# f and g of the last stage from unsplit fp32 values, on two column groups of the array

**Profile.** The page is one execution under the profiler, slowest core; times in us unless marked ns, Lnnn a source line. Parts: engine busy times, 40 slices in busy tenths (PEclk is TensorE's granted clock), DMA queues, the critical chain, the costliest instruction groups (busy, mean ns, idle before and its releaser), DMA issues.

```text
span 3048.8 us, 76805 instructions
## 1 busy us (share of the span) xinstructions
PE 2970.1 (97%) x32412; PEld 1390.8 (46%) x32412; DVE 2781.9 (91%) x2013; ACT 2719.1 (89%) x3445; POOL 434.0 (14%) x581
## 2 busy tenths in 40 slices
PE   7998999999999999999999999999999999998999
PEld 6887333333333333333333333333333333335887
DVE  5664899999999999999999999999999999997654
ACT  5555899999999999999999999999999999993444
POOL 2222011111111111111111111111111111113220
PEclk9999999999999999999999999999999999998999
DMA  8887522342234223422342234223422334224432
GB/s 301 300 314 281 168 49 52 53 124 54 51 53 125 55 50 53 123 52 55 53 123 53 53 53 123 52 55 53 123 52 55 53 59 112 55 48 151 152 92 74
DMA packets 144221, 301.77 MB, mean 99 GB/s; under 512 B 19576, under 2 KB 116304, under 8 KB 142864
## 3 DMA queue, kind: packets, MB, share of 16 engines
q1 hardware_dynamic: 119472, 207.72, 19.9%
q0 software_dynamic: 24416, 89.28, 17.9%
HBM read 117.43 MB, written 103.80 MB: 73 GB/s over the span
## 4 chain that ended last, share of the span: by engine, by line
ACT 47%; issue 23%; PE 10%; DVE 8%; DMA 1%; POOL 0%; SPq 0%; ACTq 0%; DVEq 0%
ACT b_prob L1453 46%; DVE b_other L1294 4%; DVE b_total L1294 3%; PE c_bank L263 2%; PE c_bank L264 2%; PE c_bank L265 2%; DVE b_total L1290 1%; DMA b_total<-b_prob 1%; PE b_scores L1264 1%; PE c_bank L883 1%; PE c_bank L839 1%; PE b_scores L1235 1%; PE b_out L1245 1%; PE c_bank L871 0%; DMA b_k_st<-k_scratch 0%
## 5 line engine op out<-in xcount | busy, mean ns | idle before, releaser
L1453 ACT ACTIVATE b_prob<-b_scores 128x448 f32<-128x448 f32 (+1 forms) x2800 | 2380.5, 918 | 21.4 <-PE b_scores L1235 17.1
L1245 PE MATMUL b_out<-b_prob,b_v_st 128*32 128x448 f32 x11200 | 1342.3, 551 | 0.8 <-ACT b_att L1300 0.6
L1235 PE MATMUL b_scores<-b_q_st,b_k_st 32*128 32x448 f32 x16800 | 1237.0, 395 | 16.2 <-DMA b_k_st<-k_scratch 11.7
L1235 PEld LDWEIGHTS b_scores<-b_q_st,b_k_st 32*128 32x128 f32 x16800 | 695.3, 183 | 1057.8 <-ACT b_prob L1453 930.2
L1294 DVE TENSOR_TENSOR b_other<-b_other,b_prob 128x1792 f32<-128x1792 f32 x560 | 1131.2, 2020 | 6.2 <-DVE b_total L1294 0.5
L1294 DVE TENSOR_TENSOR b_total<-b_total,b_prob 128x1792 f32<-128x1792 f32 x560 | 1127.4, 2013 | 0.2 <-ACT b_prob L1453 0.2
L1245 PEld LDWEIGHTS b_out<-b_prob,b_v_st 128*32 128x32 f32 x11200 | 227.4, 108 | 438.8 <-issue 428.4
L1586 POOL DMA_DIRECT2D b_total<-b_prob x55 | 46.6, 848 | 1188.6 <-ACT b_prob L1453 1095.4
L939 ACT ACTIVATE c_fg<-c_bank,c_bias_fg 32x448 f32<-32x448 f32 x56 | 35.1, 626 | 121.1 <-PE c_bank L265 120.3
L599 DVE SCALAR_TENSOR_TENSOR a_parts<-a_bank,a_parts 128x448 fp32r<-128x448 f32 x112 | 69.8, 623 | 63.6 <-ACT a_parts L496 63.6
L1290 DVE TENSOR_TENSOR b_total<-b_prob 128x1792 f32<-128x1792 f32 x56 | 112.9, 2016 | 15.2 <-ACT b_prob L1453 15.2
(11 more groups left out here) (145 smaller groups left out, 2054.8 us busy)
## 6 DMA issues: line engine op xcount, KB each, us to landing
b_total<-b_other POOLq DMA_DIRECT2D x55, 896.0 KB, 6.9
q_scratch<-a_parts SPq DMA_DIRECT2D x56, 448.0 KB, 6.9
k_scratch<-a_parts SPq DMA_DIRECT2D x56, 448.0 KB, 7.1
b_q_st<-q_scratch SPq DMA_DIRECT2D x56, 448.0 KB, 3.4
b_total<-b_prob POOLq DMA_DIRECT2D x55, 448.0 KB, 6.6
a_x_in<-in_x SPq DMA_DIRECT2D x28, 448.0 KB, 7.3
xT_scratch<-a_xT SPq DMA_DIRECT2D x4, 3136.0 KB, 10.3
att_scratch<-b_att SPq DMA_DIRECT2D x56, 224.0 KB, 1.9
```

Source lines behind the costliest of these rows:

```text
L1235: last = nc.tensor.matmul(scores[:, bank_of(side, h), 0:CW], k_st[g][ks][rows, cols], q_st[rows, slot, qs, :], start=n == 0, stop=n == len ...
L1245: last = nc.tensor.matmul(out_ps[h * HD:(h + 1) * HD, 0:CW], v_st[g][:, kt, h * HD:(h + 1) * HD], prob[:, ring, h, :], start=kt == 0, stop ...
L1453: nc.scalar.activation(prob[0:m, n % RING, to, :], scores[0:m, of, 0:CW], ACT.Exp, bias=-SHIFT) \
```

**Starting point.**

- median of three runs: 3046.8 us (3045.51 to 3047.97)
- profiled execution, its own time: 3050.84 us
- its span in the trace: 3048.8 us
- PE busy: 2970.1 us (97%)
- PE weight loads busy: 1390.8 us (46%)
- VectorE busy: 2781.9 us (91%)
- ScalarE busy: 2719.1 us (89%)
- GpSimd busy: 434.0 us (14%)
- last stage, 2800 to 2850 us: PE, VectorE, ScalarE busy: 48.52, 38.52, 25.12 us
- last stage, 2850 to 2900 us: PE, VectorE, ScalarE busy: 50.00, 29.99, 21.78 us
- last stage, 2950 to 3000 us: PE, VectorE, ScalarE busy: 48.91, 27.15, 23.11 us

**Task.**

```python
def _L1_conv_ref(x, Wf, bf, Wg, bg, Wh, bh):      # Wf, Wg: 256 x 32; Wh: 256 x 256
    f = jnp.einsum('bhwc,ck->bhwk', x, Wf) + bf
    g = jnp.einsum('bhwc,ck->bhwk', x, Wg) + bg
    h = jnp.einsum('bhwc,co->bhwo', x, Wh) + bh
    scores = jnp.einsum('bhik,bhjk->bhij', f, g)
    attn = jax.nn.sigmoid(scores)
    return jnp.einsum('bhij,bhjo->bhio', attn, h)

x = x + _L0_conv_ref(_gn(x), L0_conv_w_qkv, L0_conv_w_proj)
x = x + _L1_conv_ref(_gn(x), L1_conv_Wf, ...)     # _gn: group norm, 32 groups
```

**Modification.** f and g are computed by unsplit fp32 matmuls from `yn` and `w_all` in place of three fp32r passes from the split values. A chunk's 448 tokens are taken as two halves of 224. The first half writes partitions 0 to 63 of the PSUM bank (columns 0 to 63 of the array), the second partitions 64 to 127; for each of the two halves of the channels the two matmuls are issued one after the other. ScalarE copies f and g out in four pieces of 32 x 224 in place of two of 32 x 448, and the bias is loaded to 128 partitions with four transfers in place of two. f_g waits for the norm in place of the split, the split is waited for in h_rows, and the norm that overwrites `yn` waits for f_g.

```diff
--- before.py
+++ after.py
@@ -673,7 +673,7 @@
     INVERT_FIRST, INVERT_SECOND, STORE_LAST = 10, 12, 13
 
 
-    ROW, ROWS, QUADS = 64, 8, 2
+    ROW, ROWS, QUADS, HALF = 64, 8, 2, CW // 2
     early = Region(nc, "c_", EARLY, GAP)
     gap = Region(nc, "c_", GAP, LATE)
     late = Region(nc, "c_", LATE, B_RESULTS)
@@ -711,7 +711,7 @@
     w_all = late("w_all", [P, CH, FG + C])
     w_high = late("w_high", [P, CH, FG + C], F32R)
     w_low = late("w_low", [P, CH, FG + C], F32R)
-    bias_fg = late("bias_fg", [2 * CK, 1])
+    bias_fg = late("bias_fg", [4 * CK, 1])
     bias_h = late("bias_h", [P, 2, C])
 
     wp_loaded, w_loaded = sem("wp_loaded"), sem("w_loaded")
@@ -778,8 +778,10 @@
             sp.dma_start(w_all[:, :, 0:CK], Wf.rearrange("(h p) n -> p h n", p=P)).then_inc(w_loaded, 16)
             sp.dma_start(w_all[:, :, CK:FG], Wg.rearrange("(h p) n -> p h n", p=P)).then_inc(w_loaded, 16)
             sp.dma_start(w_all[:, :, FG:], Wh.rearrange("(h p) n -> p h n", p=P)).then_inc(w_loaded, 16)
-            sp.dma_start(bias_fg[0:CK], bf.rearrange("(p a) -> p a", a=1)).then_inc(w_loaded, 16)
-            sp.dma_start(bias_fg[CK:], bg.rearrange("(p a) -> p a", a=1)).then_inc(w_loaded, 16)
+            for half in range(2):
+                for j, of in enumerate((bf, bg)):
+                    sp.dma_start(bias_fg[(2 * half + j) * CK:(2 * half + j + 1) * CK],
+                                 of.rearrange("(p a) -> p a", a=1)).then_inc(w_loaded, 16)
             for e in range(2):
                 sp.dma_start(bias_h[:, e, :], bh.rearrange("(a n) -> a n", a=1).broadcast_to([P, C])) \
                     .then_inc(w_loaded, 16)
@@ -842,15 +844,17 @@
             last.then_inc(y_added, 1)
 
         def f_g(n):
+            pe.wait_ge(normed, START + CH * (n + 1))
+            pe.wait_ge(fg_read, START + 4 * n)
+            for ch in range(CH):
+                for half in range(2):
+                    last = nc.tensor.matmul(bank_fg[half * 2 * CK:(half + 1) * 2 * CK, 0:HALF], w_all[:, ch, 0:FG],
+                                            yn[:, n % 2, ch, half * ROWS // 2:(half + 1) * ROWS // 2, :],
+                                            start=ch == 0, stop=ch == CH - 1)
+            last.then_inc(fg_done, 1)
+
+        def h_rows(n):
             pe.wait_ge(yn_split, START + n + 1)
-            pe.wait_ge(fg_read, START + 2 * n)
-            for ch in range(CH):
-                last = three_passes(nc, bank_fg[0:2 * CK, 0:CW], (w_high[:, ch, 0:FG], w_low[:, ch, 0:FG]),
-                                    (yn_high[:, n % HR, ch, :, 0:SIDE], yn_low[:, n % HR, ch, :, 0:SIDE]),
-                                    ch == 0, ch == CH - 1)
-            last.then_inc(fg_done, 1)
-
-        def h_rows(n):
             for q in range(QUADS):
                 pe.wait_ge(h_read, START + max(0, 2 * n + q - 1))
                 for kk in range(2):
@@ -861,7 +865,7 @@
                 last.then_inc(h_done, 1)
 
         def scores(n):
-            pe.wait_ge(fg_read, START + 2 * (n + 1))
+            pe.wait_ge(fg_read, START + 4 * (n + 1))
             pe.wait_ge(sig_done, START + n)
             for q in range(QUADS):
                 for kk in range(2):
@@ -935,9 +939,11 @@
         def evacuate_fg(n):
             act.wait_ge(fg_done, START + n + 1)
             act.wait_ge(s_done, START + prior(n, 2))
-            for j in range(2):
-                nc.scalar.activation(fg[:, n % 2, j, 0:CW], bank_fg[j * CK:(j + 1) * CK, 0:CW], ACT.Identity,
-                                     bias=bias_fg[j * CK:(j + 1) * CK, :]).then_inc(fg_read, 1)
+            for half in range(2):
+                for j in range(2):
+                    rows = slice((2 * half + j) * CK, (2 * half + j + 1) * CK)
+                    nc.scalar.activation(fg[:, n % 2, j, half * HALF:(half + 1) * HALF], bank_fg[rows, 0:HALF],
+                                         ACT.Identity, bias=bias_fg[rows, :]).then_inc(fg_read, 1)
 
         def sigmoid(n):
             act.wait_ge(s_done, START + n + 1)
@@ -966,7 +972,7 @@
                 if 0 <= n < N:
                     evacuate_fg(n)
                 if s == 6:
-                    act.wait_ge(w_loaded, START + 16 * 7)
+                    act.wait_ge(w_loaded, START + 16 * 9)
                     nc.scalar.copy(w_high[:], w_all[:]).then_inc(w_split, 1)
                 if 0 <= n + 1 < N:
                     split_yn(n + 1)
@@ -1031,6 +1037,7 @@
             if n % NC == 0:
                 dve.wait_ge(of.rstd_done, START + n // NC // 2 + 1)
             dve.wait_ge(yn_split, START + prior(n, 2))
+            dve.wait_ge(fg_done, START + prior(n, 2))
             for ch in range(CH):
                 v.tensor_scalar(yn[:, n % 2, ch].rearrange("p (j e) t -> p e j t", e=2),
                                 y[:, n % YR, ch, :, :, 0:SIDE], of.mean[:, ch:ch + 1],
```

More of the change, by code:

```diff
@@ L844, in f_g @@
         def f_g(n):
-            pe.wait_ge(yn_split, START + n + 1)
-            pe.wait_ge(fg_read, START + 2 * n)
+            pe.wait_ge(normed, START + CH * (n + 1))
+            pe.wait_ge(fg_read, START + 4 * n)
             for ch in range(CH):
-                last = three_passes(nc, bank_fg[0:2 * CK, 0:CW], (w_high[:, ch, 0:FG], w_low[:, ch, 0:FG]),
-                                    (yn_high[:, n % HR, ch, :, 0:SIDE], yn_low[:, n % HR, ch, :, 0:SIDE]),
-                                    ch == 0, ch == CH - 1)
+                for half in range(2):
+                    last = nc.tensor.matmul(bank_fg[half * 2 * CK:(half + 1) * 2 * CK, 0:HALF], w_all[:, ch, 0:FG],
+                                            yn[:, n % 2, ch, half * ROWS // 2:(half + 1) * ROWS // 2, :],
+                                            start=ch == 0, stop=ch == CH - 1)
             last.then_inc(fg_done, 1)
         def h_rows(n):
+            pe.wait_ge(yn_split, START + n + 1)
             for q in range(QUADS):
```

**Forecast.** The prediction took the array's matmuls to bound the last stage: -13 us from shorter f and g, +1 us from copies at image boundaries, +1 us from bias transfers, sum -11 us, giving 3036 us in a range of 3030 to 3043.

**After the run.** The edit hardly moved the run time (-0.22%).

| | before | after |
|---|---|---|
| median | 3047.39 us (3043.91 to 3050.52, 10 runs) | 3040.86 us (3036.21 to 3044.94, 10 runs) |
| ratio to before | | 0.9978, 95% interval 0.9970 to 0.9986 |
| span of the profiled execution | 3048.8 us | 3036.3 us |

The change makes the kernel 6.5 us faster (by the interval between 4.3 and 9.1 us). It was forecast faster, at 3036 us in a range of 3030 to 3043: the time is in the range, but the gain is only six tenths of the 11 us forecast.

The account below looks back on a forecast made before the run.

Parts of the forecast that it names:

- TensorE bounds the stage, and a shorter f_g shortens each chunk: Last stage: the array sets the pace, other engines have slack, so each of 28 chunks shortens by what f_g saves.
- The new price of f and g, 0.9 us: Last stage, after the change: each column group gets four records of 224 tokens at 0.22 us, 0.89 us per chunk.
- The old price of f and g, 1.37 us: Last stage, before the change: six passes over 448 tokens take 1.37 us per chunk; 28 x 0.47 saves 13 us.
- Four copies on ScalarE in place of two cost nothing in a steady chunk, and something in the three steps that end an image: ScalarE, last stage: 0.35 us more per chunk, nothing in a steady chunk, 1 us added over three image boundaries.
- Two more bias transfers ahead of one that ScalarE waits for, 1 us: Bias loading: two more small transfers ahead of one ScalarE already waits 5.5 us for may add 1 us.
- The strongest way to the other side, that the groups don't overlap: Last stage: eight records take 1.8 us, 0.4 more than before, kernel near 3060 us; slower by over 0.2%: 0.07.

**Why the prediction was right in direction and too large.**

**What decides the time.** The kernel got 6.5 us faster (3047.4 to 3040.9) because two column groups of the array work at once. TensorE sets the pace of the last stage, and f and g take 0.91 us of each chunk in place of 1.20; the step of a chunk fell from 9.21 to 8.91 us, which is 28 x 0.30 = 8.4 us. With the same eight unsplit records all on one column group, f and g took 1.66 us a chunk and the kernel 3061.7 us, 0.5% slower than before. So unsplit fp32 values by themselves are the dearer way, and side by side more than makes up for it. Against that stand about 3 us given back in the three steps that end an image; 8.4 - 3.1 = 5.3 us, inside the measured interval of 4.3 to 9.1 us.

**TensorE bounds the stage, and a shorter f_g shortens each chunk: right.** The steady step fell by what f and g lost in the chain, 0.29 us, to a hundredth.

**The new price of f and g, 0.9 us: right.** It was taken from another stage's unsplit products, four groups side by side, at 0.45 us for two records of 448 columns; two groups with four records of 224 each took 0.91 us. 1.66 / 0.91 is 1.8 times faster than one group. The Trainium skill, in "TensorEngine Tiling (Array Packing)", under Theoretical Speedup, gives up to 2x where a dimension of the product is 64 or less; the 1.8 agrees.

**The old price of f and g, 1.37 us: too high, and this is the term that was mis-sized.** It was read from the start of the first of the six passes to the start of the scores. But a record starts while the matmuls ahead of it still drain: the first pass began 0.79 us after the transposes ahead of it, the first unsplit record 0.97 us after them. Measured between points that don't belong to the changed work, from the transposes' start to the scores' start, it was 2.16 us before and 1.87 us after. The term was 28 x 0.47 = 13 us and should have been 28 x 0.30 = 8.4 us. The chain of waits had it right all along, with six passes of 0.20 us.

**Four copies on ScalarE in place of two cost nothing in a steady chunk, and something in the three steps that end an image, where TensorE waits for a sigmoid behind them: right, but mis-sized.** A copy of 32 x 224 takes 0.44 us, not 0.4, so the four take 1.83 us where two took 1.28: 0.55 us more, not 0.35. With only the copies cut in four and the matmuls as before, the steady step stayed at 9.21 us and the kernel took 3051.4 us against 3048.2. TensorE's wait for the sigmoid grew from 1.09 to 1.66 us at each of the three ends, 1.7 us in all, for which 1 us was forecast. The 4.7 us that the prediction named as this wait before the change is that of the weight loads; the matmuls stood still for 3.3 us.

**What the prediction left out: the clock behind the wait.** Behind such a wait TensorE can run at half clock for some 3 us. In the profiled execution before the change that happened at one of three image ends, after it at two: at one of these passes of 256 columns started 0.21 us apart in place of 0.12, at a mean granted clock of 0.65 over 4.3 us. With only the copies cut in four it happened at all three. An end with the wait alone cost 1.4 us before and 1.9 us after, one with the half clock 2.9 and 3.4 to 3.5 us, so a fall costs about 1.5 us. 1.7 us for the waits and 1.5 us for one more fall make up the 3.1 us by which the ends grew, from 5.7 to 8.9 us. The clock does not fall at every end, so these 3.1 us are of the two profiled executions and not a fixed price. With the sigmoid taken ahead of the copies and of the rounding of yn in these three steps there was no wait and no fall, the three ends cost 0.7 us together, and the kernel took 3036.9 us. The Trainium skill, in "TensorE: Matmul & The Clock Gate", Part 1, knows two levels of this clock, 1.2 and 2.4 GHz; the trace agrees, with 0.37 and 0.20 us for a pass of 448 columns.

**Two more bias transfers ahead of one that ScalarE waits for, 1 us: not borne out.** The wait grew from 5.5 to 7.0 us, but it was 7.1 us as well in the kernel with only the copies cut in four, which has no transfers added. So the growth is not shown to be their doing. Whether any of it reached the end of the kernel stays open: the stretch from stage b to the second chunk's f and g, in which it stands, took 52.9 us after the change and 55.1 us before, at mean granted clocks of 0.90 and 0.85.

**The strongest way to the other side, that the groups don't overlap, didn't come about.** Its mechanism was that the two records of a matmul block the issue of the other group. With all four records of one group issued before the first of the other, f and g still took 0.91 us and the kernel 3042.2 us. That alternative's price was close: on one group the slot was 1.66 us and the kernel took 3061.7 us, where 1.8 us and 3060 us had been said.

**The range.** The time fell inside it although both the gain and the loss were mis-sized: -8.4 and 3.1 us in place of -13 and 2. Both errors went the same way, 5.7 us together, and the measured time is 5 us above the forecast one.

No run has the three split passes side by side; whether they would take less than 0.91 us stays open.

**What to carry to other kernels.**

To price the work that a change removes, measure between instructions that stay, on either side of it, or take it from the chain of waits; the start of its own first matmul overlaps what stands ahead and made 1.20 us look like 1.37. Where a product's output has 64 rows or fewer, try two halves of the moving data side by side on two column groups: here they took 0.91 us where one group took 1.66. And when a copy grows, look at who waits behind it in the rare steps, not in the steady one: here three steps of 28 gave back a third of the gain, by 1.7 us of longer waits and one more stretch at half clock.

**What the hardware showed that was not expected.**

- Matmuls of two column groups overlapped in both orders of issue that were run, f and g taking 0.91 us each time. With four records of one group issued ahead of the other group's four, pairs of records still started within 0.02 us of each other. The Trainium skill, in "TensorE: Matmul & The Clock Gate", Part 3, says of tiles in its traces that matmuls start and end strictly in order; here the measurement differs and decides: four records one after the other on one group and only then four on the other would need nearly the 1.66 us that eight take on one group, and the slot was 0.91 us.
- The clock fell behind waits of little more than a microsecond, but not behind each. Behind a wait of 1.1 us it fell at one of three image ends (granted clocks of 0.58 and 1.00 in the stretches behind two of them); in the four kernels whose wait is 1.6 to 1.7 us it fell at ten of twelve; with no wait, at none of three. A fall mostly cost about 1.5 us, but one image end, with all of one group's matmuls issued first, took 4.9 us beyond its step, 3 us more than the wait alone, at a mean granted clock of 0.53 over 7.2 us.
- Halving the columns of a ScalarE copy out of PSUM took its time only from 0.63 to 0.44 us: two pieces cost 0.25 us more than the whole.
- The last matmuls of stage b, which the change doesn't touch, started between 2746.6 and 2754.3 us in six profiled executions of kernels with the same stages a and b; that spread is more than the change is worth.
